# A relational graph layer on one core: 36 of Pool's row gathers are fetched row by row from SyncE instead

### Which function is being tuned?

```python
h = jnp.maximum(_layernorm(x, axis=-1), 0.0)
hx  = jnp.einsum('ni,rio->rno', h, weight)
msg = hx[edge_type, src]
agg = jax.ops.segment_sum(msg, dst, num_segments=num_nodes)
out = x + agg * 0.5 ** 0.5 + h_bias + (h @ loop_weight) * 0.5 ** 0.5
```

### What was edited?

SyncE, once it knows that the second stage runs, fetches 36 chunks (three in every eight steps: 60, 105, 151 and then every 136 further) by one 1,024-byte transfer per row, 128 a chunk, from the same kind of offset list, which grows from 23 to 59 rows. It has two buffers for them and waits, before each fetch, for the sum of the chunk two fetches back. TensorE waits for a chunk's 128 transfers on one of four semaphores. Pool gathers 1,506 chunks instead of 1,542, into 16 buffers instead of 18.

```diff
-    NB = 18
+    NB = 16
     AB = 2
+    SB = 2
...
+    SYNC_PERIOD, SYNC_FIRST = 8 * K, (60, 105, 151)
+    SYNC_PIECE = 32
...
-    list_ranges = [(K * SCALAR_STEPS[0] + SCALAR_K, K * SCALAR_STEPS.step, len(SCALAR_STEPS))]
+    sync_ranges = [(a, SYNC_PERIOD, len(range(a, E_CHUNKS, SYNC_PERIOD))) for a in SYNC_FIRST]
+    sync_chunks = sorted(a + d * i for a, d, n in sync_ranges for i in range(n))
+    list_ranges = [(K * SCALAR_STEPS[0] + SCALAR_K, K * SCALAR_STEPS.step, len(SCALAR_STEPS))] + sync_ranges
...
-        rows = sb("rows", [P, NB + AB, 2 * D], fp16)
+        rows = sb("rows", [P, NB + AB + SB, 2 * D], fp16)
...
+        sync_landed = [sem(f"sync_rows_landed{b}") for b in range(2 * SB)]
...
+            def fetch_rows(j):
+                if j >= SB:
+                    sp.wait_ge(summed, pairs_with(sync_chunks[j - SB]))
+                q = listed.index(sync_chunks[j])
+                for a in range(0, P, SYNC_PIECE):
+                    _, start = nc.values_load_multi_w_load_instructions(
+                        row_offsets[q:q + 1, a:a + SYNC_PIECE], engines=[mybir.EngineType.SP],
+                        min_val=0, max_val=(N - 1) * ROW_BYTES,
+                        skip_runtime_bounds_check_because="the sources of edges are nodes")
+                    for p in range(a, a + SYNC_PIECE):
+                        sp.dma_start(rows[p:p + 1, NB + AB + j % SB, :].bitcast(mybir.dt.uint8),
+                                     table_bytes[:, bass.ds(start[p - a], ROW_BYTES)]).then_inc(sync_landed[j % (2 * SB)], 16)
...
+                sp.wait_ge(list_ready, 1)
+                for j in range(len(sync_chunks)):
+                    fetch_rows(j)
...
+                        elif c in sync_chunks:
+                            j = sync_chunks.index(c)
+                            pe.wait_ge(sync_landed[j % (2 * SB)], 16 * P * (j // (2 * SB) + 1))
+                            now = rows[:, NB + AB + j % SB, :]
```

### Where does the old version spend its time?

How to read it: one execution, slowest core, us unless ns; L and a number is a source line. 1 busy time by engine, 2 the same in 40 slices (tenths; PEclk the granted TensorE clock), 3 DMA queues, 4 the chain that set the end, 5 groups by cost and what they waited for, 6 DMA issues and landing times.

```text
span 2523.3 us, 36365 instructions
## 1 busy us (share of the span) xinstructions
PE 1647.3 (65%) x10568; PEld 1255.1 (50%) x10568; DVE 1277.5 (51%) x4142; ACT 343.1 (14%) x427; POOL 1557.3 (62%) x1646
## 2 busy tenths in 40 slices
PE   0002676676677777677677677677676767677777
PEld 0002465455555555555555555555555555555556
DVE  5264454454454555455454555555554555555544
ACT  4162011011011011011011111011111111111100
POOL 7706666666666666666666666666666666666663
PEclk9999788887778887778887888788878888888889
DMA  7454333333333333333333333333333333333332
GB/s 285 167 205 129 101 106 110 102 109 110 101 108 109 102 111 108 100 108 108 102 110 110 107 103 109 105 109 106 111 102 110 107 104 108 109 105 106 112 101 83
DMA packets 133927, 290.09 MB, mean 115 GB/s; under 512 B 34510, under 2 KB 77386, under 8 KB 130654
## 3 DMA queue, kind: packets, MB, share of 16 engines
q0 software_dynamic: 78624, 214.80, 27.9%
q10 hardware_dynamic: 49922, 54.25, 6.3%
q1 hardware_dynamic: 5180, 18.71, 2.2%
HBM read 262.02 MB, written 25.60 MB: 114 GB/s over the span
## 4 chain that ended last, share of the span: by engine, by line
PE 48%; another core or an unknown queue 17%; issue 16%; DVE 15%; DMA 2%; DVEq 1%; ACT 0%; POOL 0%; POOLq 0%; SPq 0%; ACTq 0%
PE psum L968 30%; PE psum L1031 13%; DVE room L835 9%; DVE onehot L760 3%; PE psum L973 2%; DMA h_table<-room 2%; PE psum L1017 1%; DVE stats L623 1%; PE psum L939 1%; DVEq L822 1%; DVEq L835 0%; DVE mv L630 0%; DVE room L665 0%; ACT psum L485 0%
## 5 line engine op out<-in xcount | busy, mean ns | idle before, releaser
L419 POOL DMA_INDIRECT rows<-h_table,src_i x1542 | 1463.5, 949 | 911.3 <-issue 476.1
L968 PE MATMUL psum<-w_sb,room 128*128 128x256 f32 x3104 | 1096.2, 470 | 231.6 <-issue 123.3
L835 DVE TENSOR_TENSOR room<-room,psum 128x256 f32 x1661 | 693.1, 417 | 1060.3 <-remote 738.3
L1031 PE MATMUL psum<-onehot,rows 128*128 128x128 f16 x6260 | 679.2, 238 | 342.3 <-issue 313.7
L1031 PEld LDWEIGHTS psum<-onehot,rows 128*128 128x128 f16 x6260 | 511.6, 108 | 608.3 <-issue 457.2
L968 PEld LDWEIGHTS psum<-w_sb,room 128*128 128x128 f32 x3104 | 634.3, 231 | 337.9 <-issue 277.6
L760 DVE TENSOR_SCALAR onehot<-lane,base_i 128x128 f16<-128x128 f16 x1565 | 430.8, 276 | 65.1 <-DVE room L835 1.0
L508 ACT COPY room<-zeros 128x2048 f32<-128x2048 f32 x94 | 178.5, 1899 | 1853.9 <-DVE result L788 1058.7
L973 PE MATMUL psum<-w_sb,own_hT 128*128 128x256 f32 x384 | 131.0, 425 | 3.4 <-issue 3.4
L1073 PE MATMUL psum<-unfit_p,ones 128*1 128x6 f32 x2 | 0.2, 169 | 185.9 <-DVE room L665 185.9
L408 POOL DMA_INDIRECT raw<-x,src_i x96 | 92.8, 966 | 31.2 <-issue 29.0
(11 more groups left out here) (68 smaller groups left out, 269.4 us busy)
## 6 DMA issues: line engine op xcount, KB each, us to landing
rows<-h_table ACTq DMA_DIRECT2D x2944, 1.0 KB
rows<-h_table,src_i POOLq DMA_INDIRECT x1542
own<-h_table ACTq DMA_DIRECT2D x97, 128.0 KB
own_x<-x ACTq DMA_DIRECT2D x97, 128.0 KB
out<-result ACTq DMA_DIRECT2D x97, 128.0 KB
room<-x SPq DMA_DIRECT2D x12, 1024.0 KB
h_table<-room ACTq DMA_DIRECT2D x12, 1024.0 KB
w_sb<-weight SPq DMA_DIRECT2D x2, 1024.0 KB
```

Of the source, the lines that this page charges most:

```text
L419: nc.gpsimd.indirect_dma_start(out=rows[:, q % NB, :], out_offset=None, in_=table[:, :], in_offset=bass.IndirectOffsetOnAxis(ap=src_i[:, c ...
L835: nc.vector.tensor_tensor(window, window, sum_of(c).rearrange("p (a w) -> p a w", w=W), ALU.add).then_inc(added, 1)
L968: nc.tensor.matmul(bank[:, 0:D], nodes[:, m, :], w_sb[:, h, r, :], start=(m == 0), stop=False)
L1031: last = nc.tensor.matmul(sum_of(c)[:, h * P:(h + 1) * P], now[:, part * D + h * P:part * D + (h + 1) * P], onehot[:, k, :], start=(part = ...
```

### How long did it take before?

| | before |
|---|---|
| median of 3 runs | 2533.01 us (2524.98 to 2533.3) |
| profiled execution, its own time | 2524.98 us |
| its span | 2523.3 us |
| TensorE busy | 1647.3 us (65%) |
| Pool busy | 1557.3 us (62%) |
| VectorE busy | 1277.5 us (51%) |
| ScalarE busy | 343.1 us (14%) |
| mean share of the 16 DMA engines, 200 to 2200 us | 0.35 |

### What happened to the run time?

The kernel now needs 17.8% more time.

| | median us | runs | against the kernel before |
|---|---|---|---|
| before | 2533.11 (2524.98 to 2533.54) | 8 | |
| changed | 2982.16 (2972.01 to 2990.2) | 8 | 1.1778, 95% interval [1.1757, 1.18] |

The changed kernel is slower by 17.8%, 449 us. Its profiled execution has a span of 2977.4 us.

What follows compares the result with a forecast made beforehand. It took a cycle of Pool's gathers and TensorE's 2 us recoveries to bound the second stage: 2533 - 45 = 2488 us, plus 5 to 10 us of TensorE's waits for SyncE's rows, forecast 2494 us, range 2465 to 2575 us.

Steps and rivals of the forecast that it cites:

- SyncE thus just keeps up: Second stage: SyncE needs 63 us a chunk, some 2250 us for 36, within 2330 us; TensorE's few waits cost 5 to 10 us.
- way to the slower side: SyncE and ScalarE slow each other by a tenth or so; 36 chunks take about 2500 us, end near 2700 us; slower 0.26.
- The crawl of TensorE: Second stage: single matmuls with unexplained idle, 5 to 7 us in every 12, ending about 2 us after Pool lacks buffers.
- Eight gathers in 12.1 us between two pauses: Second stage's cycle: Pool's gathers for some eight chunks at 1.26 us each, then a 2 us wait, give 12.1 us.
- The 45 us for 36 gathers: Pool in the second stage: 36 gathers fewer at 1.26 us each save 45 us if the cycle holds.
- The two buffers less: Pool's buffers in the second stage: two less shorten Pool's lead but add no gathers.

### Why was the prediction wrong?

It forecast 2494 us (2465 to 2575) and a faster kernel; the time was 2982.16 us, 17.8% slower.

- **The main cause.** SyncE can't issue one chunk's 128 row transfers in the time in which the others need that chunk. It issued without a pause for 2741.64 us, 76.2 us for each of its 36 chunks, where the kernel before passed 45 chunks in 62.3 us; TensorE waited for its rows 35 times, 597.9 us in all. With half as many transfer instructions for the same packets and bytes, and all else as in the change, the kernel took 2513.06 us instead of 2982.16.

- **"SyncE thus just keeps up": the step that failed.** The prediction took a stretch of the kernel before in which ScalarE issued 32 rows in 15.70 us, made that 63 us for a chunk of 128, and compared 36 times that with the length of the second stage. The term came out 13 us too low (76.2 us), and there was no margin for it, as 62.3 us were needed. Two things were missing, of about the same size. First, the stretch holds no load of offsets. SyncE needs four a chunk, and they took 264.5 us in the changed kernel, 7.3 us a chunk. They could have been read before: ScalarE's own load in front of its 32 rows took 2.17 us in the median of 92, and 36 x (63 + 4 x 2.17) = 2580 us is over the 2330 us of the second stage. Second, a row took SyncE 0.54 us in the changed kernel (76.2 less 7.3, by 128) instead of 0.49.

- **Why a row cost more: the issue has no fixed price.** In one fetch of the changed kernel a row took 0.32 us while Pool stood still and over 1 us after it had gathered for some time without a break. With SyncE off the path (19 chunks fetched instead of 36) and the gathers flowing, two whole fetches took 92.46 and 88.18 us. So the true demand was about 90 us against 62 us. The changed kernel settles at 76.2 us in between because each wait of TensorE stops Pool, and SyncE issues quickly until some gathers have run again. It wasn't the choice of the one stretch: ScalarE's 92 stretches of 32 rows in the kernel before took 14.5 us in the mean (10.9 to 17.9), 58 us a chunk, so reading them all would have put the term lower still. ScalarE's pace isn't SyncE's. In the changed kernel, in the same stretches, ScalarE took 0.46 us a row and SyncE 0.62, loads left out, and SyncE was the slower in all 92. Why the two differ stays open.

- **What slows the issue was taken for ScalarE.** The prediction's way to the slower side had the right shape (SyncE too slow, TensorE waiting) and the wrong partner and size: SyncE and ScalarE slowing each other, 2700 us. Without ScalarE's row transfers SyncE needed 73.5 us a chunk instead of 76.2 and the kernel took 2906.92 us. With every second gather of Pool left out it needed 60.7 us and the kernel took 2422.07 us, in one run. Row by row, with at most one gather started in the 3 us before, a row took 0.33 us with ScalarE or without; with two or more it took 0.67 us without ScalarE and 0.78 us with it. Pool's gathers are what slows SyncE, by the larger part, and ScalarE adds to it.

- **The crawl of TensorE is caused by the gathers, as the prediction read it.** It took the single matmuls with unexplained idle time before them for something that Pool's gathers cause and that ends when Pool has paused for 2 us. With every second gather left out, TensorE's unexplained idle time before its sums fell from 268.4 us in the changed kernel to 27.5 us, in one run. That shows the gathers as the cause; the 2 us pause as what ends a crawl was seen in the timelines only and not tried alone. Eight gathers in 12.1 us between two pauses is not the whole pattern either: in the kernel before, Pool waited for sums 217 times in some 2330 us, once in 10.7 us and 7.1 gathers, as some pauses follow each other in 6 to 7 us.

- **The 45 us for 36 gathers: about the right price, but given back.** A gather less was put at 1.26 us. The kernel with 19 of SyncE's fetches took 2544.76 us when Pool left those gathers out and 2564.18 us when it made them too: 1.0 us each, with 0.5 to 1.5 us by the intervals. What the sum left out is that SyncE's issues cost the others as well: added with nothing taken from Pool, 2,432 of them made the kernel 1.3% slower, 33 us. In that kernel TensorE idled 525.7 us without visible reason before its sums and products, against 437.0 us in the kernel before: SyncE's issues make it crawl more. Hence 19 fetches end 0.5% above the kernel before. With 36 fetches at half the instructions, 2,304, SyncE was off the path and 20 of the 45 us were left.

- **The two buffers less** were given no cost. The kernel before with 16 buffers instead of 18 took 0.9992 of its time [0.9976, 1.0008].

The Trainium skill ("DMA: Bandwidth & Descriptors", section "Issuing engines are not separate DMA queues") says that starting transfers on several engines at once saves only the sequencers' time for it, "which is usually small relative to the DMA itself". This case is not the usual one: the row transfers are 1 KB each, and SyncE's issue of them, 76.2 us for 128 of them, is what the other engines wait for.

### What carries over to other kernels?

Work moved to an idle engine's queue has a rate of its own. Before moving it, put the target's time per item beside the interval at which the items are needed, loads of offsets included. The rate of another engine at the same instruction doesn't stand for it, however many stretches are read (0.46 against 0.62 us a row here); a kernel in which the target fetches a few chunks, off the path, gives the true rate. An idle sequencer isn't free either: here 19 chunks' row transfers cost the other engines 33 us, and the gathers that they replaced were worth about 20. If a transfer per row is used, the count of instructions is what to lower: half of them for the same bytes took SyncE off the path.

### What did the runs show of the hardware?

- A transfer of one row at an offset held in a register costs SyncE 0.32 us when the gathers are stopped (a move of 29 ns, a transfer instruction of 220 ns, and small gaps). The load of 32 offsets took 2.11 us (median of 144; the line below is from the changed kernel).

```profile
L379 SPq TENSOR_LOAD <-row_offsets x144: 39/2111/2266, 208.1 to 2937.7; - x144
```

- After some gathers without a break the sequencers of SyncE and TensorE go forward in steps of about 0.70 us, with an instruction or a few in each. In the stretch from 1407 to 1416 us of the changed kernel Pool made six gathers, and SyncE issued eight rows. The DMA share was only 0.33 there; from 1416.5 to 1422.9 us, just after a pause of Pool, it was 0.41, and neither engine crawled. So it isn't that the DMA engines were full.
- SyncE issues row transfers more slowly than ScalarE does in the same stretches (0.62 against 0.46 us a row in the changed kernel).
- What in the gathers causes the steps stays open. The Trainium skill ("Runtime: NRT & Kernel Launch", section "Instruction fetch mechanics") states that a sequencer fetches its own instructions through a DMA queue, mostly hidden. The trace shows no such fetch in the slow stretch. These are all the queues that moved packets from 1407 to 1416 us (packets, MB, share of the 16 engines), and the instruction queues, q8 and q14, are not among them:

```profile
q0 software_dynamic: 343, 0.92, 32.0%
q10 hardware_dynamic: 29, 0.01, 0.6%
q1 hardware_dynamic: 24, 0.01, 0.5%
```

So the steps are not fetches under way. Whether a sequencer waited for one that had not begun, or for something else, no run here shows.
